# Eleven layer norms of a graph network, done by chunks of five tiles inside the stages that read them

## The edit

Eleven of the twelve `normalise` stages go. Their work is done by a `Normed` inside the stage that follows: VectorE takes the statistics one chunk ahead of the norming, ScalarE takes the square roots of one chunk at a time, and TensorE waits for a chunk of normed tiles rather than for all. On ScalarE's list all five square roots stand ahead of the stage's own work, and on VectorE's list the whole norm does. In `tables` with `vec`, it stands after the weights have come. A norm of a norm (`twice`) is computed from the statistics of `K.X`: the second factor is the reciprocal root of v(1+eps)+eps^2, and in the attention layer the plain norm is written beside it. The gathers and comparisons of the second `Bounds` go from the second norm of the top-2 layer into its `turn`, and the buffer that takes the comparisons' unused output holds ten tiles instead of 25. In the mixture layer `turn` goes ahead of the router. `project` and `tables` get the same hooks as `turn`, which is shown.

```diff
-        self.junk = S.sb("bjunk", [P, NT, COLS], bf16)
+        self.junk = S.sb("bjunk", [P, 2 * CHUNK, COLS], bf16)
...
         act.wait_ge(self.gathered[c], 16 * CHUNK)
+        await_(act, counted, c - 1)
         for t in range(c * CHUNK, (c + 1) * CHUNK):
-            ins = act.activation(self.junk[:, t, :], self.got[:, t, :], ACT.Sign, bias=self.K.limit[self.side][:, t:t + 1],
+            ins = act.activation(self.junk[:, t % (2 * CHUNK), :], self.got[:, t, :], ACT.Sign, bias=self.K.limit[self.side][:, t:t + 1],
                                  accum_out=self.K.above[self.side][:, t:t + 1])
...
-def normalise(K, name, src, dst, gamma=None, beta=None, bounds=None):
+def normalise(K, name, src, dst, gamma=None, beta=None):
...
+class Normed:
+    def __init__(self, K, S, src, dst, gamma=None, beta=None, plain=None, twice=False):
+        self.K, self.src, self.dst, self.plain, self.twice = K, src, dst, plain, twice
+        self.vectors = (gamma, beta) if gamma is not None else None
+        self.CH = NT // CHUNK
+        self.bn = S.sb("n_bn", [P, NT, 6])
+        self.mv = S.sb("n_mv", [P, NT, 2])
+        self.st = S.sb("n_st", [P, 2, 2, NT])
+        self.gb = S.sb("n_gb", [P, 2, D]) if gamma is not None else None
+        self.var_ready, self.root, self.loaded, self.ready = (S.sem("n_" + x) for x in ("v", "r", "ld", "rdy"))
+
+    def load(self, sp):
+        if self.vectors is not None:
+            for i, v in enumerate(self.vectors):
+                sp.dma_start(self.gb[:, i, :], v.partition_broadcast(P)).then_inc(self.loaded, 16)
+
+    def statistics(self, dve, link, c):
+        tiles = slice(c * CHUNK, (c + 1) * CHUNK)
+        for t in range(c * CHUNK, (c + 1) * CHUNK):
+            ins = dve.bn_stats(self.bn[:, t, :], self.src[:, t, :])
+        link(ins)
+        for t in range(c * CHUNK, (c + 1) * CHUNK):
+            ins = dve.bn_aggr(self.mv[:, t, :], self.bn[:, t, :])
+        link(ins)
+
+        if self.twice:
+            dve.tensor_scalar(self.st[:, 0, 1, tiles], self.mv[:, tiles, 1], 1.0 + EPS, EPS * EPS, ALU.mult, ALU.add)
+        dve.tensor_scalar(self.st[:, 0, 0, tiles], self.mv[:, tiles, 1], EPS, None, ALU.add).then_inc(self.var_ready, 1)
+
+    def finish(self, dve, link, c):
+        tiles = slice(c * CHUNK, (c + 1) * CHUNK)
+        of = 2 if self.twice else 1
+        dve.wait_ge(self.root, c + 1)
+        link(dve.reciprocal(self.st[:, 1, 0:of, tiles], self.st[:, 0, 0:of, tiles]))
+        for t in range(c * CHUNK, (c + 1) * CHUNK):
+            mean, factor = self.mv[:, t, 0:1], [self.st[:, 1, i, t:t + 1] for i in range(2)]
+            if self.plain is not None:
+                dve.tensor_scalar(self.plain[:, t, :], self.src[:, t, :], mean, factor[0], ALU.subtract, ALU.mult)
+            if self.vectors is not None:
+                ins = dve.scalar_tensor_tensor(self.dst[:, t, :], self.src[:, t, :], mean, self.gb[:, 0, :], ALU.subtract, ALU.mult)
+            else:
+                ins = dve.tensor_scalar(self.dst[:, t, :], self.src[:, t, :], mean, factor[0], ALU.subtract, ALU.mult)
+        if self.vectors is not None:
+            link(ins)
+            for t in range(c * CHUNK, (c + 1) * CHUNK):
+                factor = self.st[:, 1, int(self.twice), t:t + 1]
+                ins = dve.scalar_tensor_tensor(self.dst[:, t, :], self.dst[:, t, :], factor, self.gb[:, 1, :], ALU.mult, ALU.add)
+        ins.then_inc(self.ready, 1)
+
+    def compute(self, dve, link):
+        if self.vectors is not None:
+            dve.wait_ge(self.loaded, 32)
+        self.statistics(dve, link, 0)
+        for c in range(self.CH):
+            if c + 1 < self.CH:
+                self.statistics(dve, link, c + 1)
+            self.finish(dve, link, c)
+        dve.wait_ge(self.ready, self.CH)
+
+    def roots(self, act):
+        of = 2 if self.twice else 1
+        for c in range(self.CH):
+            tiles = slice(c * CHUNK, (c + 1) * CHUNK)
+            act.wait_ge(self.var_ready, c + 1)
+            act.activation(self.st[:, 0, 0:of, tiles], self.st[:, 0, 0:of, tiles], ACT.Sqrt).then_inc(self.root, 1)
+
+    def wait(self, pe, c):
+        pe.wait_ge(self.ready, c + 1)
...
-def turn(K, name, src, T, gate=None):
+def turn(K, name, src, T, gate=None, norm=None, bounds=None):
...
+        if bounds is not None:
+            work, counted = Bounds(K, bounds, S), S.sem("bc")
...
             @block.gpsimd
             def _(pool):
+                if bounds is not None:
+                    work.fetch(pool)
                 pool.memset(zeros[:, :], 0.0).then_inc(zeroed, 1)
...
                     await_(pe, kept, c - 1)
+                    if normed is not None:
+                        normed.wait(pe, c)
                     transpose_chunk(pe, K, ps[c % 2], src, c).then_inc(turned, 1)
...
             @block.scalar
             def _(act):
+                if normed is not None:
+                    normed.roots(act)
                 for c in range(CH):
...
                     ins.then_inc(copied, 1)
+                    if bounds is not None and c > 0:
+                        work.compare(act, c - 1, counted)
+                if bounds is not None:
+                    work.compare(act, CH - 1, counted)
+                    act.wait_ge(counted, CH)
...
+                if normed is not None:
+                    normed.compute(dve, S.link(dve, "n_l"))
                 if gate is not None:
                     dve.wait_ge(loaded, 32)
                 for c in range(CH):
...
 def message_layer(K, a):
     nc = K.nc
     A, B = K.dram("mA", (N, D)), K.dram("mB", (N, D))
-    normalise(K, "m0_", K.X, K.H)
     W = a["L0_gnn_mW1"]
-    project(K, "m1_", K.H, [W[0:D, :], W[D:2 * D, :]], [None, a["L0_gnn_mb1"]], [A, B], bounds=0)
+    project(K, "m1_", K.H, [W[0:D, :], W[D:2 * D, :]], [None, a["L0_gnn_mb1"]], [A, B], bounds=0, norm=(K.X, K.H))
     indices(K, 0)
...
-    normalise(K, "t0_", K.X, K.H)
-    normalise(K, "t1_", K.H, K.H, a["L0_ffn_gamma"], a["L0_ffn_beta"], bounds=1)
...
-        turn(K, "t2_", K.H, T, gate=(a["L0_ffn_Wr"], a["L0_ffn_br"], 8, logit))
+        turn(K, "t2_", K.H, T, gate=(a["L0_ffn_Wr"], a["L0_ffn_br"], 8, logit),
+             norm=(K.X, K.H, a["L0_ffn_gamma"], a["L0_ffn_beta"], None, True), bounds=1)
...
-    normalise(K, "a0_", K.X, K.H)
...
-            normalise(K, "a1_", K.H, H2[0:P], a["L1_gnn_ln1_g"], a["L1_gnn_ln1_b"])
             project(K, "a2_", H2[0:P], [a["L1_gnn_W" + c] for c in "kv"], [a["L1_gnn_b" + c] for c in "kv"], [kv[:, 0:D], kv[:, D:]],
-                    head_bias=a["L1_gnn_be"])
+                    head_bias=a["L1_gnn_be"], norm=(K.X, H2[0:P], a["L1_gnn_ln1_g"], a["L1_gnn_ln1_b"], K.H, True))
             Q = H2
...
-        normalise(K, "a8_", K.H, K.H, a["L1_gnn_ln2_g"], a["L1_gnn_ln2_b"])
         T = tuple(S.sb(f"T{i}", [128, 2, NT * 128], fp32r) for i in range(2))
-        turn(K, "a9_", K.H, T)
+        turn(K, "a9_", K.H, T, norm=(K.H, K.H, a["L1_gnn_ln2_g"], a["L1_gnn_ln2_b"]))
...
-    normalise(K, "s0_", K.X, K.H)
-            turn(K, "s1_", K.H, None, gate=(a["L1_ffn_gate_w"], a["L1_ffn_gate_b"], EX, logit))
+            turn(K, "s1_", K.H, None, gate=(a["L1_ffn_gate_w"], a["L1_ffn_gate_b"], EX, logit), norm=(K.X, K.H))
...
-    normalise(K, "g0_", K.X, K.H)
...
-            tables(K, f"g{layer}a_", K.H, a[f"L2_gnn_W{layer}"], lead, rest, vec=a[f"L2_gnn_a{layer}"], row=row, minus=minus)
+            tables(K, f"g{layer}a_", K.H, a[f"L2_gnn_W{layer}"], lead, rest, vec=a[f"L2_gnn_a{layer}"], row=row, minus=minus,
+                   norm=(K.X, K.H) if layer == 1 else None)
...
-    normalise(K, "d0_", K.X, K.H)
-        turn(K, "d1_", K.H, T, gate=(a["L2_ffn_wr"], a["L2_ffn_br"], 1, w))
+        turn(K, "d1_", K.H, T, gate=(a["L2_ffn_wr"], a["L2_ffn_br"], 1, w), norm=(K.X, K.H))
...
-    normalise(K, "v0_", K.X, K.H)
-        tables(K, "v1_", K.H, WT, lead, rest, bias=a["L3_gnn_b"])
+        tables(K, "v1_", K.H, WT, lead, rest, bias=a["L3_gnn_b"], norm=(K.X, K.H))
...
-    normalise(K, "x0_", K.X, K.H)
...
+        turn(K, "x1_", K.H, T, norm=(K.X, K.H))
...
-        turn(K, "x1_", K.H, T)
```

## The computation

```python
def _layernorm(x, axis=-1, eps=1e-05):
    m = jnp.mean(x, axis=axis, keepdims=True)
    v = jnp.var(x, axis=axis, keepdims=True)
    return (x - m) / jnp.sqrt(v + eps)

h = _layernorm(x)                    # every layer; mean 0, variance v / (v + eps)
hn = _layernorm(h) * gamma + beta    # the top-2 mixture and the attention layer too
```

## Baseline

| | |
|---|---|
| time, median of 3 (lowest to highest) | 6407.44 us (6397.16 to 6429.24) |
| the profiled execution, time and span | 6402.98 us, 6401.2 us |
| busy share of the span: PE, DVE, ACT, POOL | 66%, 59%, 26%, 47% |
| granted TensorE clock, mean | 0.818 |

### Profiler output for the unedited kernel

One profiled execution on the slowest core, in us unless ns is written; L12 is line 12 of the kernel. 1 busy time (PEld: TensorE's weight loads), 2 busy tenths in 40 slices (PEclk: granted clock), 3 DMA queues, 4 the chain that ended last, 5 costly groups with the idle time before them and its releaser, 6 DMA issues. The chain is left out here.

```text
span 6401.2 us, 79024 instructions
## 1 busy us (share of the span) xinstructions
PE 4230.8 (66%) x24756; PEld 3684.5 (58%) x24756; DVE 3787.0 (59%) x8243; ACT 1669.6 (26%) x2155; POOL 3024.5 (47%) x2769
## 2 busy tenths in 40 slices
PE   0115788888563999952888882567839796279864
PEld 0114666666343888841767662564539696277864
DVE  7873888888414554451888883530078686743434
ACT  2312333333212221200222220111126464512211
POOL 0004777777554777302888864437437373330000
PEclk9557999898775999975798995778969897688977
DMA  9303555555402222113777762003212121001100
GB/s 107 4 16 124 179 180 178 180 178 177 125 8 60 56 60 63 33 37 108 228 234 235 246 216 59 16 30 102 71 46 78 57 77 42 14 5 62 62 9 27
DMA packets 544882, 606.11 MB, mean 95 GB/s; under 512 B 257025, under 2 KB 456877, under 8 KB 543214
## 3 DMA queue, kind: packets, MB, share of 16 engines
q1 hardware_dynamic: 400793, 340.34, 19.8%
q0 software_dynamic: 143808, 262.13, 13.8%
HBM read 409.18 MB, written 212.53 MB: 97 GB/s over the span
## 5 line engine op out<-in xcount | busy, mean ns | idle before, releaser
L636 POOL DMA_INDIRECT dense<-copies,cell x784 | 880.9, 1124 | 580.1 <-POOLq L100 324.7
L1295 POOL DMA_INDIRECT m_got<-mB,m_at x392 | 415.2, 1059 | 133.4 <-issue 133.4
L960 POOL DMA_INDIRECT t_trec<-natural,edge x392 | 399.9, 1020 | 161.9 <-issue 119.2
L1295 POOL DMA_INDIRECT m_got<-mA,m_at x392 | 403.6, 1030 | 133.1 <-issue 122.5
L1470 PE MATMUL m_prod<-m_W,m_xT 128*128 128x256 f32 x1568 | 390.8, 392 | 0.0
L1470 PEld LDWEIGHTS m_prod<-m_W,m_xT 128*128 128x128 f32 x1568 | 281.7, 189 | 77.7 <-issue 47.3
L1812 PE MATMUL t_hp<-t_T,t_w1l 128*128 128x320 f32 x1280 | 292.7, 316 | 26.4 <-DVE t_c2b L1745 24.4
L2230 POOL DMA_INDIRECT a_got<-aKV,idx x256 | 262.5, 1026 | 76.7 <-issue 75.8
L1729 DVE CAST t_hidl<-t_hid 128x640 fp32r<-128x640 f32 x160 | 86.0, 538 | 346.7 <-ACT t_hid L1860 345.0
L1424 ACT ACTIVATE m_act<-m_pre 128x1024 f32<-128x1024 f32 x98 | 103.6, 1057 | 671.0 <-DVE m_pre L1362 671.0
L1460 PE MATMUL m_tp<-ident,m_xn 128*128 128x128 f32 x784 | 131.2, 323 | 219.1 <-DVE m_xn L1402 218.5
(11 more groups left out here) (769 smaller groups left out, 14195.8 us busy)
## 6 DMA issues: line engine op xcount, KB each, us to landing
sums<-a_out SPq DMA_DIRECT2D x49, 1088.0 KB
sums<-m_out SPq DMA_DIRECT2D x98, 512.0 KB, 3.7
dense<-m_blank SPq DMA_DIRECT2D x196, 195.3 KB
s_w<-in_L_ffn_w SPq DMA_DIRECT2D x16, 1024.0 KB
g1b_count<-dense SPq DMA_DIRECT2D x75, 183.1 KB
g2b_count<-dense SPq DMA_DIRECT2D x75, 183.1 KB
rec<-t_trec POOLq DMA_DIRECT2D x28, 476.0 KB, 5.5
dense<-copies,cell POOLq DMA_INDIRECT x784
```

The source lines that it names most:

```text
L636: pool.indirect_dma_start(K.dense[k], bass.IndirectOffsetOnAxis(ap=K.cell[k][:, t:t + 1], axis=0), K.copies[:, t:t + 1], None, bounds_chec ...
L960: pool.indirect_dma_start(self.got[slot][:, j, :], None, self.K.natural, bass.IndirectOffsetOnAxis(ap=self.K.edge[:, t:t + 1], axis=0)).th ...
L1295: pool.indirect_dma_start(got[slot][m][:, j, :], None, tables[m], bass.IndirectOffsetOnAxis(ap=at[slot][:, j, c:c + 1], axis=0)).then_inc( ...
```

## A guess before measuring

The prediction took the kernel, where changed, as a row of stages waiting for one another, with VectorE's norm time on the path. Savings 20 + 47 + 18 + 34 = 119 us from 6407 gave 6288 us, range 6262 to 6328.

## Measured

The edit saved 1.5% of the run time.

The kernel after takes 6310.68 us, the median of four runs (6309.55 to 6313.2); the kernel before, with one more run, 6402.30 us (6396.07 to 6429.24). That is 92 us less, where 119 were forecast. The ratio is 0.9849, with a 95% interval from 0.9834 to 0.9864; the two medians themselves divide to 0.9857, which lies inside it. The profiled execution has a span of 6308.7 us.

A forecast was written before the change was run, and what follows sets the result against it.

The forecast's parts named there:

- a norm's VectorE work stays and lies on the path: Each changed place: statistics 8.26 us and norming 8.16 us stay on the path; only the next stage's start goes, 11.15 us VectorE idle.
- four more rounds of small operations: Each merged norm: four more small rounds (add, reciprocal) are added, about 2 us.
- Top-2, 47 us forecast: Top-2 layer: one statistics set, one plain norming and the gather-stalled stage go; turn runs beside gathers; 47 us off.
- The forecast's own terms: Top-2 layer: a norm of 34 us (statistics 10, weighted passes 20, rounds 4), then about 30 us, replace 112.9 us.
- Message layer, 20 us forecast: Message layer: transfers bound the stage, last gather reaches ScalarE at 554.64 us; gathers start and stage ends about 20 us earlier.
- The weighted norm ahead of attention's feed-forward: Attention layer's weighted norm before its turn: 1 us off, taken from the table.
- Attention's first weighted norm: Attention, norms and projection: statistics, a boundary and the projection's start go, gamma's load is waited for; 18 us off.
- Switch, depth, convolution, mixture and GAT, 33 us forecast: Five later places, from the table: switch 8, depth 7, convolution 9, mixture 5, GAT 4 us off (GAT's weights awaited first).
- The way to slower that was named: Nine norms' 45 chunks: uncovered ScalarE rounds cost 2.5 us each (112 us); with gather stalls 6430 us; slower chance 0.01.
- the gathers' stall until the norms end: Second part of the way to slower: gathers stall until the norms end, costing 30 us.

## Afterwards

### Why the prediction was right in direction and 23 us too low

The forecast was 6288 us, in a range of 6262 to 6328; measured were 6310.68 us against 6402.3 (ratio 0.9849, interval 0.9834 to 0.9864).

The main cause is the top-2 mixture layer. Its stretch from the end of the stage before to the start of the stage after fell from 117.1 to 68.4 us, and with the change made there alone the kernel gained 51 of the 92 us (6346.5 against 6397.3). Two things make it up. The norm of a norm is computed from the statistics of the first, which saves the second's statistics, the plain norming and a whole stage: with this undone the stretch is 19.5 us longer and the kernel took 6325.7 us. And the 25 gathers of that layer's edge lookup, 1.5 us each on GpSimd, with ScalarE's comparisons behind them, run beside the norm and the turn instead of in a stage that they ended: with the gathers held back until the norm is done, and nothing else changed, the stretch is 20.1 us longer and the kernel took 6334.5 us. Moving only the gathers from the norm's stage into the turn, in the kernel before, shortens the stretch by 14.7 us. If the two parts add up, they make 39.6 of the stretch's 48.7 us; no run took both away at once. The other 9 fit the merged boundary and the turn's start under the norm, which no run took apart.

The forecast took 119 us off, and the stretches where the change acts lost 89. Of the 30 us between, 7.8 lie in the message layer, 9.6 in the attention layer's two weighted norms, and 14.3 in the five plain norms of the later layers; the top-2 layer gave 1.7 more than forecast. Point by point:

- That a norm's VectorE work stays and lies on the path, and only the start of the next stage goes: right. VectorE's busy time fell by only 12 us in 3787; the plain norm went from 19.1 to 20.9 us in the switch layer, for four more rounds of small operations, where 2 us were allowed.
- Top-2, 47 us forecast, 48.7 measured: right in what goes and what runs side by side, and so near partly by luck. The forecast's own terms (a norm of 34 us and then 30 us, in place of 112.9 us) give 49 and not 47. The norm took 34.0 us (1925.7 to 1959.7), but the rest up to the last logits took 24.7 us, 5 less than forecast. Against that stand 4.3 us more of idle time before the first statistics, since VectorE now waits for gamma and beta there, and 1.2 us more between the last logits and the next stage.
- Message layer, 20 us forecast, 12.2 measured. This step failed: it took the last of the layer's 25 gathers, which reached ScalarE at 554.64 us, for what ends the stage. The gathers did end early (the last comparison moved by 31 us), but the stage ends with the stores of its own results. In the kernel before, the last two, of 625 KB each, were issued at 548.6 and 548.9 us, the last comparison ended at 558.3, and the next stage started at 566.1; after the change some 16 us still lie between the last stores' issue and the next stage. What moved the stores gives the 12.2 us: the first product came 6.3 us earlier counted from the stage before, the time from it to the last stores is 4.8 us shorter, and the wait behind them 1.1 us shorter. No run changed the stores.
- The weighted norm ahead of attention's feed-forward, 1 us gained in the forecast, 4.6 lost. The forecast let VectorE wait for gamma only in attention's first norm. Put ahead of the statistics, the wait holds all three weighted norms: with it moved behind the statistics of two chunks, the three places took 4.5, 4.4 and 5.3 us less, and the one at hand came out 0.7 us ahead of the kernel before. In the kernel before, the stage began with statistics and gamma came under them.
- Attention's first weighted norm, 18 forecast and 14.0 measured: the same wait, 7.17 us of idle time, which the forecast named without a figure of its own. With the wait moved the place is 18.4 us shorter than in the kernel before.
- Switch, depth, convolution, mixture and GAT, 33 us forecast, 18.7 measured: the start of the next stage was priced too high in all five. What the traces show is that TensorE's products hardly overlap the norm. In the switch layer, after (ScalarE's root, then its first copy, TensorE's first products, VectorE's norming of the last two chunks):

```profile
4177.38 1.70 DVE L1153 TENSOR_SCALAR H<-X,s_n_mv,s_n_st 125x256 f32<-125x256 f32 x5
...
4181.44 0.21 ACT L1176 ACTIVATE s_n_st<-s_n_st 125x5 f32<-125x5 f32 x1 [3.95 <-DVE s_n_st L1139]
4181.53 1.70 DVE L1153 TENSOR_SCALAR H<-X,s_n_mv,s_n_st 125x256 f32<-125x256 f32 x5
4181.55 2.30 ACT L1742 ACTIVATE s_rowsT<-s_ps 128x1250 f32<-128x1250 f32 x2
4182.80 4.37 PE L1714 MATMUL s_Y<-s_W,s_rowsT 128*125 128x8 f32 x20 [5.41 <-ACT s_rowsT L1742]
4183.15 0.18 DVE L1145 RECIPROCAL s_n_st<-s_n_st 125x5 f32<-125x5 f32 x1
4183.37 1.71 DVE L1153 TENSOR_SCALAR H<-X,s_n_mv,s_n_st 125x256 f32<-125x256 f32 x5
...
4187.21 0.20 DVE L1754 TENSOR_TENSOR s_logit<-s_Y,s_bias 125x40 f32<-125x40 f32 x1 [2.13 <-PE s_Y L1714]
```

ScalarE's list has all five square roots ahead of the first copy, so the copy of a chunk normed 10 us earlier waits for the fifth root (4181.44), and the products start at 4182.80, 2.3 us before the norm's end. What another order would bring was not tried by a run. In GAT, where 4 us were forecast and 0.4 measured, the norm now stands behind the load of weights and their products, 5.8 us of idle time and 1.4 us of work at the start of the stage; the kernel before had the same 5.8 and 1.4 us behind the norm, so they are not hidden in either.

- The way to slower that was named, rounds through ScalarE that the next chunk's statistics don't cover: it did not come, and neither did the gathers' stall until the norms end (the longest took 1.41 us). In the switch layer's lines above VectorE's norming starts at 4181.53, 0.09 us after the start of the next root, with no idle time before it.

What stays open is what the chunks themselves bring. With one piece of 25 tiles per norm, in the same merged stages, the kernel took 6341.9 us, 55 us less than its kernel before and not 92; but the one execution that was traced (6319.0 us, the fastest of four) shows 16 us of loss in the places changed. Code that no kernel here changed varies enough to blur this: the message layer behind its projection took from 1353.6 to 1369.1 us over the eight traces, the top-2 layer behind its turn from 707.3 to 718.0.

### What to carry to other kernels

When stages are merged, price each place by what really ends it: look past the last instruction of the engines to the stores' landing, and check which list holds back the new overlap. The large gain came from a whole pass taken away and from long independent work (the gathers) moved beside the norm, 20 us each; a merged boundary alone gave 0.4 to 6.4 us in each of the five layers that had nothing else. A wait for small constants belongs in front of their first use, not at the head of the list.

### What the runs showed of the hardware

A gather issued by GpSimd can be held up by VectorE's work on SBUF. Each weighted norming makes two passes of 25 `scalar_tensor_tensor` with two SBUF inputs, and where such a pass ran in one piece (10 us), in the kernel before and with one piece of 25 tiles, one or two gathers were issued behind its start in 1.21 to 1.44 us, and the next one took 7.2 to 8.0 us and ended 1.1 us after the pass. In passes of five plus five (2.07 us each), broken by statistics, the longest of 25 gathers took 1.41 us, and with no norming beside them 1.26 us. A run of 25 statistics in a row (one SBUF input, 8.26 us) held none: the gathers beside it took 1.21 to 1.25 us.

The Trainium skill, page "SBUF — State Buffer", section "SBUF: two separate sides", says that GpSimd can't write a gather's descriptors while VectorE holds the port pair the two share, and that an operation with two SBUF inputs holds it only against a GpSimd operation that reads SBUF. The stalls of 7.2 to 8.0 us fit the second, as a gather here reads its row numbers (`row_at`) from SBUF; no run tells whether it was this reading or the writing of the descriptors that waited.

The other way round, plain norming (`tensor_scalar`, SBUF to SBUF) took 2.10 us for five tiles beside gathers in the message layer and 1.70 us without them in the switch layer (the line at 4177.38 above), which adds 2 us to a norm: all 25 tiles took 10.4 us against 8.5. The message layer's line in the kernel after:

```profile
478.33 2.10 DVE L1153 TENSOR_SCALAR H<-X,m_n_mv,m_n_st 125x256 f32<-125x256 f32 x5
```
